# Layer norm of the second block moved behind its matmuls, and set-up work moved between engines

## What was changed

The norm is no longer applied to t before the matmuls. The gate and the experts multiply t itself, and the mean and 1/std of each token are brought in afterwards: the logits have mean times the column sums of the gate's weights taken off and are scaled by 1/std; the expert weights are scaled by 1/std, and the mean's part goes into the bias matmul, whose weight rows grow from 8 to 16 with minus the column sums of each expert. Those sums are computed once (`expert_sums`, `bias_rows`). So the split of t into high and low reads the residual's result in SBUF, and the transposes of the normalised t back to channels are gone. 1/std comes from a power on GpSimd instead of a root on ScalarE and a reciprocal. The order of the third stage's calls changes with it, and the last chunk of the scan gets a body of its own. In the set-up the semaphores' first counts are given by VectorE and GpSimd instead of ScalarE, and ScalarE makes the high parts of the weights.

```diff
@@ set-up @@
+            for s in begun[first_signals:]:          # GpSimd
+                pool.sem_inc(s.sem, 1)
+            for s in begun[:first_signals]:          # VectorE
+                dve.sem_inc(s.sem, 1)
-            for s in counted:                        # ScalarE
-                if s.start == 1:
-                    act.sem_inc(s.sem, 1)
             copy_x(0)
+            for k in range(KC):
+                one, two = bank[2 + 4 * k], bank[3 + 4 * k]
+                act.wait_ge(weights_t, 3 * (k + 1))
+                for w, src in ((win[0][:, k, 0:512], one[:, :]), (win[0][:, k, 512:MI * P], two[:, 0:MI * P - 512]),
+                               (wout[0][:, k, :], two[:, 2 * P:4 * P])):
+                    act.activation(w, src, ACT.Copy).then_inc(weights_high, 1)
             statistics(front, 0)
-            high_weights()
+            dbc_weights()
+            low_weights_of_part(0)
             normalised(front, 0)
-            low_weights_of_all()
+            low_weights_of_part(1)
@@ TensorE @@
+            def expert_sums():
+                pe.wait_ge(kbd_zero, 6)
+                pe.wait_ge(wexp_low, WEXP_PARTS)
+                pe.matmul(bank[1][0:2 * E, 0:C], ident[0:E, 0:2 * E], expb[:, :], start=True, stop=False)
+                for e in range(E):
+                    for k in range(KC):
+                        for w in wexp:
+                            last = (e, k) == (E - 1, KC - 1) and w is wexp[1]
+                            pe.matmul(bank[1][0:2 * E, 0:C], minus_one[:, E - 1 - e:3 * E - 1 - e], w[:, e * KC + k, :],
+                                      start=False, stop=last)
+                for k in range(KC):
+                    last = pe.matmul(bank[1][:, C:C + E], ones, gateraw[:, k, :], start=(k == 0), stop=(k == KC - 1))
+                last.then_inc(sums_full, 1)
-            def normalised_by_channels(v, xn=xn3, banks=(0, 1)):
-                pe.wait_ge(xn3_ready.sem, xn3_ready.at(v, TPH))
-                for k in range(KC):
-                    pe.wait_ge(t_copied[k].sem, t_copied[k].at(v, 1))
-                    transpose_tiles(bank[banks[k]], lambda i: xn[:, i, k * P:(k + 1) * P]).then_inc(xn_full[k].sem, 1)
                 experts(v, par, 2, 4)
                 weights_by_experts(v, par)
+                if ahead:
+                    y_by_channels(b if hf == 0 else b + 1, nxt)
                 experts(v, par, 4, 6)
                 weighted_biases(v)
+                experts(v, par, 6, 9)
                 if ahead:
                     out_proj(v + 1)
-                experts(v, par, 6, 9)
+                experts(v, par, 9, 12)
                 if ahead:
                     t_by_tokens(v + 1)
-                experts(v, par, 9, 14)
-                if ahead:
-                    normalised_by_channels(v + 1)
-                experts(v, par, 14, 16)
+                experts(v, par, 12, 14)
                 if ahead:
                     logits(v + 1, nxt)
-                    experts(v + 1, nxt, 0, 1)
+                experts(v, par, 14, 15)
+                if ahead:
                     logits_by_tokens(v + 1)
-                    experts(v + 1, nxt, 1, 2)
+                experts(v, par, 15, 16)
+                if ahead:
+                    experts(v + 1, nxt, 0, 2)
                 result_by_channels(v, par, ahead)
-                if y_ahead:
-                    y_by_channels(b + 1, hf)
+            def last_body():
+                c, prior = Chunk(CHUNKS - 1), Chunk(CHUNKS - 2)
+                products(c, 0, 1)
+                columns(c)
+                for h in range(HEADS):
+                    y_states(prior, h)
+                products(c, 1, 4)
+                out_proj(0, FRONT_BANKS, 0, 1)
+                products(c, 4, 6)
+                out_proj(0, FRONT_BANKS, 1, 2)
+                products(c, 6, S)
+                for h in range(HEADS):
+                    y_kernel(prior, h)
@@ GpSimd @@
+            def deviation3(v):
+                pool.wait_ge(stats3.sem, stats3.at(v, 1))
+                pool.tensor_tensor(rstd[:, 0:TPH], mv[:, 0:TPH, 1], root[:, 0:TPH], ALU.pow).then_inc(rstd3.sem, 1)
+                if q == CHUNKS - 2:                  # gathers of the second half, before: all at the end
+                    ...
+                    gather_first(1, second_half[0:3])
@@ ScalarE @@
-            def x3_high(v, par, banks):
+            def x3_high(v, par):
                 for k in range(KC):
-                    act.wait_ge(xn_full[k].sem, xn_full[k].at(v, 1))
-                    act.activation(x3h[par][:, k, :], bank[banks[k]][:, :], ACT.Copy).then_inc(x3h_ready.sem, 1)
+                    act.wait_ge(t_ready.sem, t_ready.at(v, k + 1))
+                    act.activation(x3h[par][:, k, :], tcm[:, k, :], ACT.Copy).then_inc(x3h_ready.sem, 1)
@@ VectorE @@
+            def shifts(own, par):
+                own.did(dve.tensor_tensor(soft[par][:, 1], bc(mv[:, 0:TPH, 0], 2, E), bc(gate_sums[:, :], 1, TPH), ALU.mult))
+            def bias_rows():
+                dve.wait_ge(sums_full, 1)
+                for j in (0, 2):
+                    dve.tensor_copy(expb3[j * PART:j * PART + 2 * E, :], bank[1][0:2 * E, 0:C]).then_inc(sums_taken, 1)
+                dve.tensor_copy(gate_sums[:, :], bank[1][:, C:C + E]).then_inc(sums_taken, 1)
+                dve.wait_ge(sums_taken, 3)
+                dve.tensor_tensor(expb3[PART:PART + 2 * E, :], bank[1][0:2 * E, 0:C], expb3[0:2 * E, :].bitcast(F32),
+                                  ALU.subtract).then_inc(sums_taken, 1)
-            def normalise(own, v, par, xn=xn3):
-                dve.wait_ge(std3.sem, std3.at(v, 1))
-                own.did(dve.reciprocal(rstd[:, 0:TPH], std[:, 0:TPH]))
-                own.settle()
-                for i in range(TPH):
-                    dve.tensor_scalar(xn[:, i, :], ttm[par][:, i, :], mv[:, i, 0:1], rstd[:, i:i + 1],
-                                      ALU.subtract, ALU.mult).then_inc(xn3_ready.sem, 1)
                 softmax_in:
                 dve.tensor_tensor(sf[:, 0], bank[3][:, 0:TPH * E].rearrange("p (t e) -> p t e", e=E),
-                                  bc(gateb[:, :], 1, TPH), ALU.add).then_inc(m3_free[1].sem, 1)
+                                  sf[:, 1], ALU.subtract).then_inc(m3_free[1].sem, 1)
+                own.did(dve.tensor_tensor(sf[:, 0], sf[:, 0], bc(rstd[:, 0:TPH], 2, E), ALU.mult))
+                own.settle()
+                own.did(dve.tensor_tensor(sf[:, 0], sf[:, 0], bc(gateb[:, :], 1, TPH), ALU.add))
                 softmax_out:
+                own.did(dve.tensor_tensor(sf[:, 1], sf[:, 2], bc(rstd[:, 0:TPH], 2, E), ALU.mult))
+                own.settle()
+                dve.tensor_tensor(wide[par][:, :, :, E:2 * E], bc(sf[:, 1], 2, 3), bc(bc(mv[:, 0:TPH, 0], 2, 3), 3, E),
+                                  ALU.mult).then_inc(w3_ready.sem, 1)
                 step3:
+                add_experts(v, par, 0)
                 if ahead:
                     gate_y(nb, nhf)
-                add_experts(v, par, 0)
                 add_experts(v, par, 1)
                 low_weights(v)
...
                 add_experts(v, par, 6)
-                if ahead:
-                    low_part(v + 1, 1 - par)
-                add_experts(v, par, 7)
                 if ahead:
                     softmax_in(own, v + 1, 1 - par)
                     own.end()
+                add_experts(v, par, 7)
```

More of the change, by code:

```diff
@@ L201, in metaformer @@
         expb3 = sb("expb3", [3 * PART, C], F32R)
+        minus_one = sb("minus_one", [P, 4 * E - 1], F32R)
+        gate_sums = sb("gate_sums", [P, E])
+        ones = hs[1][:, :]
         lgt = dists[0:E, 0, :, :].rearrange("e t n -> e (t n)")
@@ L241, in metaformer @@
         weights_split = sem("weights_split")
+        weights_high = sem("weights_high")
         wexp_high = sem("wexp_high")
@@ L318, in metaformer @@
         kbd_zero = sem("kbd_zero")
+        sums_full = sem("sums_full")
+        sums_taken = sem("sums_taken")
         rg0_ready = sem("rg0_ready")
@@ L338, in metaformer @@
         t_copied = [signal(f"t_copied{i}", 1) for i in range(2)]
-        xn_full = [signal(f"xn_full{i}", 1) for i in range(2)]
         x3l_ready = [signal(f"x3l_ready{i}", 1) for i in range(2)]
@@ L350, in metaformer @@
         stats3 = signal("stats3", 1)
-        std3 = signal("std3", 1)
-        xn3_ready = signal("xn3_ready", TPH)
+        rstd3 = signal("rstd3", 1)
         x3h_ready = signal("x3h_ready", KC)
@@ L357, in metaformer @@
         out_stored = signal("out_stored", 16)
-        dve3_soft = signal("dve3_soft", 8)
-        dve3 = signal("dve3", 2 * TPH + 2)
+        dve3_soft = signal("dve3_soft", 9)
+        dve3 = signal("dve3", 2 * TPH + 4)
         dve3_ffn = signal("dve3_ffn", TPH * (E // 2))
+        begun = [s for s in counted if s.start == 1]
+        first_signals = begun.index(bt_ready)
         block = ctx.enter_context(nc.Block())
@@ L687, in batch @@
```

(137 more changed lines are left out.)

40 lines of the change are left out of this document (14 added, 26 removed).

## The program it belongs to

```python
x = x + conv_ref(ln_c(x), ...)            # in_proj, conv, two-head scan in a permuted order, gate, out_proj
t = to_tokens(x)                          # (8, 1024, 256)
t = t + ffn_ref(ln_t(t), gate_w, gate_b, expert_w, expert_b)

def ln_t(v, eps=1e-05):
    m = mean(v, axis=-1); s = var(v, axis=-1)
    return (v - m) / sqrt(s + eps)

def ffn_ref(x, ...):
    g = softmax(x @ gate_w + gate_b)      # 8 experts
    w = g * (g >= 0.1); w = w / sum(w)
    return sum over e of w[:, e] * (x @ expert_w[e] + expert_b[e])
```

## The kernel as it stood

| what | value |
|---|---|
| time of the profiled execution | 990.71 us |
| its span | 988.9 us |
| TensorE busy | 900.1 us (91%) |
| VectorE, ScalarE, GpSimd busy | 749.5, 532.2, 461.3 us |
| 0 to 30 us (set-up): TensorE busy, granted clock | 13.84 us, 0.80 |
| 60 to 420 us (rows and scan): the same | 314.94 us, 0.93 |
| 420 to 460 us (last chunks, into the third stage) | 30.33 us, 0.78 and 0.88 |
| 485 to 510 us (third stage, a stall inside) | 18.41 us, 0.86 |
| 540 to 940 us (third stage, steady) | 396.30 us, 1.00; VectorE 319.82 us |

### Its profile

One profiled execution on the slowest core, in us unless ns is written; L12 is line 12 of the kernel. 1 busy time (PEld: TensorE's weight loads), 2 busy tenths in 40 slices (PEclk: granted clock), 3 DMA queues, 4 the chain that ended last, 5 costly groups with the idle time before them and its releaser, 6 DMA issues.

```text
span 988.9 us, 15670 instructions
## 1 busy us (share of the span) xinstructions
PE 900.1 (91%) x4658; PEld 696.2 (70%) x4658; DVE 749.5 (76%) x2015; ACT 532.2 (54%) x1037; POOL 461.3 (47%) x533
## 2 busy tenths in 40 slices
PE   3999999898788877878699999999999999999997
PEld 3787888786455554545577787778777777787776
DVE  5687889664688888767487777878877878787875
ACT  2777778677899999874133333333332333333330
POOL 2145578887488888865523244034232440340000
PEclk8899999998599999879899999999999999999999
DMA  5226775456346455524401413104013140040000
GB/s 174 86 86 219 197 198 179 137 140 196 92 142 192 147 154 151 191 88 151 169 28 38 149 42 125 66 21 170 32 53 127 42 156 35 21 170 21 22 8 36
DMA packets 63689, 110.07 MB, mean 111 GB/s; under 512 B 18538, under 2 KB 44436, under 8 KB 60564
## 3 DMA queue, kind: packets, MB, share of 16 engines
q1 hardware_dynamic: 54388, 90.23, 28.3%
q0 software_dynamic: 7168, 18.03, 6.0%
q10 hardware_dynamic: 2080, 1.19, 0.5%
HBM read 61.51 MB, written 47.92 MB: 111 GB/s over the span
## 4 chain that ended last, share of the span: by engine, by line
PE 62%; DVE 9%; POOL 8%; ACT 7%; issue 7%; DMA 4%; another core or an unknown queue 1%; ACTq 1%; SPq 0%; DVEq 0%; POOLq 0%
PE bank L1469 33%; PE bank L1174 6%; PE bank L1405 5%; PE bank L1378 5%; POOL sm L735 4%; PE bank L1433 3%; DMA res_gate_scratch<-rg 2%; ACT rg L979 2%; ACT dtri L987 2%; PE bank L1321 2%; DMA score_scratch<-score 1%; PE bank L1185 1%; PE bank L1417 1%; DVE bst L1660 1%
## 5 line engine op out<-in xcount | busy, mean ns | idle before, releaser
L804 POOL TENSOR_TENSOR ssm<-ssm,rg 128x512 f32<-128x512 f32 x30 | 35.2, 1194 | 267.5 <-DVE ssm L1958 267.5
L1469 PE MATMUL bank<-wexph,xhl 128*128 128x512 f32 x512 | 145.7, 407 | 7.6 <-DVE xf L2072 7.6
L1469 PE MATMUL bank<-wexph,cr 128*128 128x512 f32 x512 | 143.2, 401 | 0.1
L792 POOL DMA_INDIRECT xtm<-y_scratch,idxu x112 | 109.6, 978 | 61.3 <-issue 30.3
L1469 PEld LDWEIGHTS bank<-wexph,xhl 128*128 128x128 f32 x512 | 94.2, 190 | 30.7 <-DVE xf L2072 9.7
L1469 PEld LDWEIGHTS bank<-wexph,cr 128*128 128x128 f32 x512 | 93.4, 188 | 21.9 <-DVE ysb L2072 1.7
L735 POOL TENSOR_TENSOR sm<-sm,rg 128x512 f32<-128x512 f32 x80 | 102.0, 1275 | 9.3 <-DVE rg L1884 3.4
L979 ACT ACTIVATE rg<-dists,aown 128x512 f32<-128x512 f32 x128 | 82.4, 732 | 4.7 <-POOL sm L735 4.7
L1884 DVE TENSOR_TENSOR rg<-rg,bank 128x512 f32<-128x512 f32 x112 | 72.4, 679 | 14.8 <-PE bank L1321 13.8
L2067 DVE SCALAR_TENSOR_TENSOR xf<-bank,soft,xf 128x256 f32<-128x256 f32 x128 | 56.7, 478 | 33.0 <-remote 24.3
L1469 PE MATMUL bank<-wexpl,xhl 128*128 128x512 f32 x256 | 81.1, 398 | 0.0
(11 more groups left out here) (317 smaller groups left out, 2048.3 us busy)
## 6 DMA issues: line engine op xcount, KB each, us to landing
xin<-in_x SPq DMA_DIRECT2D x16, 1024.0 KB, 6.6
res_gate_scratch<-rg SPq DMA_DIRECT2D x16, 1024.0 KB
rg<-res_gate_scratch SPq DMA_DIRECT2D x8, 2048.0 KB
y_scratch<-ysb SPq DMA_DIRECT2D x16, 512.0 KB, 2.8
out<-stage SPq DMA_DIRECT2D x16, 512.0 KB, 2.7
rows_scratch<-stage SPq DMA_DIRECT2D x8, 580.0 KB
bc_scratch<-r SPq DMA_DIRECT2D x16, 288.0 KB
rows_scratch<-xr SPq DMA_DIRECT2D x6, 580.0 KB
```

What stands on the lines that cost most here:

```text
L792: pool.indirect_dma_start(out=xtm[:, t, h * P:(h + 1) * P], out_offset=None, in_=y_d[b // GB].rearrange("q p s c -> (q p s) c"), in_offset ...
L804: pool.tensor_tensor(z[:, k, :], z[:, k, :], rg[:, k, cols], ALU.add).then_inc(z_ready.sem, 1)
L1469: last = pe.matmul(bank[4 + i][:, :], x_[:, k, i * P:(i + 1) * P], w[:, 2 * ep * KC + k:2 * ep * KC + k + KC + 1:KC, :], start=(n + k == 0 ...
```

## Forecast, written ahead of the run

TensorE was taken to set the pace in the steady third stage. The terms 13 - 2 + 4 + 2 + 4 - 4 gave 17 us off 991 to 995 us, so 975 us, range 966 to 985.

## Measured

Faster: a run takes 2.9% less time than it did.

The changed kernel took 963.33 us (median), the kernel before 992.14 us in the same comparison: a ratio of 0.9709, 95% interval 0.9687 to 0.9731, 28.8 us less. The profiled execution has a span of 959.6 us against 988.9 us.

What follows compares the result with a forecast made beforehand.

Steps and rivals of the forecast that it cites:

- the gain of a steady half: Third stage, TensorE: removed transposes save 0.79 us a half, 12 us over 15 halves, about 13 us with short waits.
- The allowance for the new order: Third stage: y's gating waits for same-step transposes, the bias matmul for work behind it; 2 us lost over all halves.
- 1.5 us a half as the worst: Strongest opposing case: VectorE's chain delays every bias matmul, 24 us in all, ending near 998 us; no separate chance given.
- VectorE stays off the path: Third stage: VectorE, with about 80 us free, loses four passes over t and gains a few operations on 32 elements.
- The set-up: Start of kernel: ScalarE's late first copies and VectorE's conversions before the normalised x move off the chain, about 4 us gained.
- The expert sums: Last image of the first stage: 32 added matmuls of 256 columns at 0.16 us, 5 us, of which 4 counted lost.
- The first half: Around the third stage's first half: 4 us from the old chain and small waits, 2 us average from the 491 us stall.
- the two terms: Around the first half: 4 us for the norm chain and small waits, 2 us for the 7.19 us stall at 491 us.

## Looking back

### Why the prediction had the direction right and the size wrong

**The main cause** of the 28.8 us is the third stage, where TensorE sets the pace: a half of 512 tokens fell from 32.63 to 31.33 us, 18 of the 29 us over 14 halves. The transposes of the normalised t back to channels are gone, and so are the stops of TensorE at both ends of the chain that fed them. With eight equal transposes put back into each half and nothing else changed, a half took 32.22 us, 0.89 us more, and the kernel 975.6 us instead of 963.3 us (spans of 975.1 and 959.6 us). The stops were not put back by a run; they are read from the starts in the kernel before.

**The step that failed most: the gain of a steady half.** The prediction took 0.79 us for the transposes and about 0.1 us for waits, and so 13 us. The 0.79 us was right (0.89 us when put back, with the slower matmuls right behind). The waits were not: with the new wait of the changed kernel removed by moving one step on VectorE, a half took 30.65 us, 1.98 us less than before, so that the stops were worth about 1.1 us, not 0.1. Of this, 0.8 us stood around the transposes and in front of the logits that multiply the normalised t. The other 0.3 us stood behind the bias matmul, where the out-projection waited for the low part of the gated y; the new order of the calls took that away, and the prediction had no term for it. The profile of before lists only 1.9 us of waits in front of those transposes, in six places over all halves, and 0.5 us in front of the logits. It leaves out short stops: the end of a matmul is modelled, and the row of one reaches past the start of the next. Comparing starts (1.69 us for a unit that elsewhere takes 1.40 us) shows them.

**The allowance for the new order: too small.** The prediction named the danger, that VectorE's chain from the transposed y through the gating, two additions and the low weights would hold up the bias matmul, and allowed 2 us, with 1.5 us a half as the worst. It happens in nearly every half: 0.43 us in the profile, 0.69 us in the length of the half, some 9 us in all. With the gating behind the low weights it is gone and the kernel took 952.9 us. The allowance was too small by 7 us, and the larger gain above hides it. The prediction's reason that VectorE stays off the path, since it has less to do, did not hold either: VectorE was busy 15 us less in all (734.4 against 749.5 us), but the order of its work put a step of it in front of TensorE. What left it with the norm was one pass over t in four pieces (1.38 us a half), not four passes.

**The set-up: 4 us predicted, near 7 us measured.** Putting both parts of the old set-up back into the changed kernel brought the start of the second image from 22.99 to 29.72 us and made the span 7.7 us longer. The 4 us were right for the start of the first image's transposes, 20.36 us before and 16.21 us after. What the prediction had no term for lies behind them: to the second image it took 10.66 us before, 9.58 us with the old set-up put back and 6.78 us after. Part of this is the clock: the twelve matmuls of the first in-projection took 5.26, 4.42 and 2.88 us, at a granted clock of 0.50, 0.56 and 1.00 from 20 to 30 us. The clock is not a sure gain of the new set-up, though: in two further kernels with the same new set-up it was 0.76 and 0.90 there, and these matmuls took 4.97 and 3.71 us.

**The expert sums: 4 us predicted, 4.5 us measured.** At the place where they run the lead falls from 6.7 to 2.2 us. Their shape was estimated at 0.16 us and ran at 0.12 us (32 in 3.75 us), but the six small matmuls issued with them count too: with the 32 left out, that stretch still took 1.43 us, against 0.69 us in the kernel before.

**The first half: 6 us predicted, about 8 us measured.** The chain of copy, statistics, norm and transposes around the first half gave 2.8 us by the first bias matmul, where 4 us were forecast. From there to the second bias matmul the changed kernel gained 6.2 us, of which 1.3 us are the steady gain. The rest is the one stall at 484 to 491 us, of 7.2 us before and 3.1 us after, and the lower clock behind it. It was not shown what makes it long or short: in the runs of this study that distance was 41.9 us before and between 33.3 and 38.8 us in the changed kernel and its variants, so part of this gain may be chance, and that the sum of the two terms came near is partly luck.

By the terms: 13, minus 2, 4, 2, 4, minus 4 were predicted, 17 us in all. Measured were 18 net of the new wait where 11 were forecast, 8 where 6 were, about 7 where 4 were, and minus 4.5 where minus 4 was: 28 to 29 us. Three of the four came out above the forecast and the sums' cost near it; the steady halves have 7 of the missing 12 us.

### What to carry to other kernels

Where one engine has no idle time, take the length of the repeated stage from the starts of the same instruction and compare it with the sum of its parts; the difference holds the short stops that no idle column shows. A side chain that ends in front of the busy engine can cost more than its own matmuls: here it was 0.89 us of transposes and 0.8 us of stops at its start and its end, and taking it away was worth both. After a change of order, look for the new wait that repeats in each turn: here one of 0.43 us cost 0.69 us a half, and moving one step on the feeding engine took it away.

### What the runs showed of the hardware that was not expected

**The clock of the set-up differs between runs of the same set-up.** Windows view of TensorE from 20 to 30 us, first the kernel before, then the changed kernel:

```profile
20.00:30.00 10.00, 7.89 (x26) 6.68 (x27) 6.56 (x15) 3.62 (x5) 0.12 (x3) 0.50 0.00 0
```

```profile
20.00:30.00 10.00, 9.25 (x47) 7.50 (x48) 5.11 (x9) 7.90 (x11) 0.00 (x0) 1.00 0.34 105
```

and the first four in-projection matmuls, before, after, and in the kernel with the gating moved behind the low weights:

```profile
25.76 2.05 PE L1174 MATMUL bank<-xhl,winh 128*128 128x512 f32 x4 [1.75 <-DVE xhl L1680]
...
20.11 1.17 PE L1196 MATMUL bank<-xhl,winh 128*128 128x512 f32 x4 [1.57 <-DVE xhl L1725]
...
20.17 2.01 PE L1196 MATMUL bank<-xhl,winh 128*128 128x512 f32 x4 [0.26 <-DVE xhl L1725]
```

Before, TensorE had waited 7.10 us and then ran at 0.50, the lower level of 1.2 GHz: the four matmuls took 2.05 us. After, it had waited 3.27 us and ran at 1.00, 2.4 GHz, and the four took 1.17 us. With the semaphores' first counts given by ScalarE again the wait was 5.5 us and the clock 0.89, with the high parts of the weights made by VectorE again 4.2 us and 0.73, with both 6.65 us and 0.56. The clock is thus not in step with the length of the pause. Nor is it the same for the same set-up: with the later gating the pause was 3.0 us, the first four matmuls took 2.01 us and the clock was 0.90; with the eight transposes put back these were 3.4 us, 2.05 us and 0.76; with the sums left out 3.4 us, 1.17 us and 1.00. The Trainium skill, page "TensorE: Matmul & The Clock Gate", section "What's actually happening", says that a gate passes half of the clock's pulses to an array that has been idle and all of them to a busy one; the two levels of these rows agree with that.

**A stall with the inputs ready.** Early in the third stage VectorE stood for 8.69 us before an addition whose matmuls had ended by 483.0 us, and the profile names no engine of this core:

```profile
481.48 0.48 DVE L2067 SCALAR_TENSOR_TENSOR xf<-bank,soft,xf 128x256 f32<-128x256 f32 x1 [1.58 <-remote]
490.65 0.48 DVE L2067 SCALAR_TENSOR_TENSOR xf<-bank,soft,xf 128x256 f32<-128x256 f32 x1 [8.69 <-remote]
```

In the changed kernel ScalarE stood so for 4.31 us, from 490.65 us on, in front of a copy, and TensorE waited for that copy:

```profile
495.70 0.91 PE L1429 MATMUL bank<-ident,sm 128*96 128x128 f32 x4 [3.10 <-ACT stage L1132]
```

Each of the other traces has such a row of ScalarE too, of 2.9 to 8.1 us, between 480 and 503 us. Shorter rows of this kind come later as well (up to 2.4 us on VectorE before, up to 4.6 us on ScalarE with the later gating), but TensorE is not listed as waiting for them. The cause stays open; no experiment was made on it.
